# Gate rows and the row scale of a norm read back from DRAM, two copies on ScalarE, and other piece sizes of a maximum

### What does this kernel compute?

```python
# layer 0: u = reaction-diffusion step of x, as 4096 tokens of 256
logits = u @ w_gate.T                      # 8 experts
gates  = softmax of the top 2 logits, 0 for the other 6
x = x + sum_e gates[:, e] * (gelu(u @ w_fc[e].T) @ w_proj[e].T)
# layer 1: y = x @ W[subject].T + b[subject], flat = y
xn = (flat - mean) * rsqrt(var + 1e-5) * ln_scale + ln_bias
xa = xn @ attn_w.T + attn_b + flat
x = x + gelu((gelu(xa @ w1[e] + b1[e]) @ w2[e] + b2[e]) @ next_w.T + next_b)   # e by slice of 512 tokens
# layer 2 (not touched): scores = gate product of x; experts choose tokens by softmax(scores)
# layer 3, second product: h = silu(conv(...)), 1024 wide, quantised to 8 bits with
scale = 127.0 / jnp.clip(jnp.max(jnp.abs(h), axis=-1, keepdims=True), 1e-05)
```

### What does the change do?

In layers 0 and 1 the gates are no longer split into bf16 parts. They are turned in float32 (four transposes, now ahead of layer 1's first product in TensorE's order), copied by ScalarE to SBUF and stored to DRAM. For each expert a load then writes one row to all 128 partitions of one of three buffers (`gb`), and VectorE multiplies from there. The row scale `rstd` is stored to DRAM element by element and loaded back onto 128 partitions (`rbc`); `rdiag` and its product are gone. These transfers are issued by SyncE in one fixed order with the other loads and stores. The copies of `xr` and `pt` move from VectorE to ScalarE, and `sc` is turned by transposes instead of products. VectorE makes one split of weights (`lower_part(j, 0)`) ahead of the scaling by `rbc` instead of behind it. In layer 3 the pieces hold 2, 3 and 3 chunks.

```diff
-            def store(l):
+            def store_gates(n):
+                if not is_first(n):
+                    sp.wait_ge(hg_ready, PARTS * E * n)
+                sp.wait_ge(gt_ready, n + 1)
+                sp.dma_start(scratch["places"][bass.ds(n, 1), :, :, :].rearrange("o q e n -> e (o q) n"),
+                             gt[:, :].rearrange("e (q n) -> e q n", q=Q)).then_inc(gt_stored, 16)
+                sp.wait_ge(gt_stored, 16 * n + 16)
+            def spread_gate(n, e):
+                if e >= GR:
+                    sp.wait_ge(hg_ready, PARTS * (E * n + e - GR) + 1)
+                sp.dma_start(gb[:, e % GR, :].rearrange("p (q n) -> p q n", q=Q),
+                             scratch["places"][bass.ds(n, 1), :, e, :].to_broadcast([P, Q, S])).then_inc(gb_in[e % GR], 16)
+
+            def spread_scale(j):
+                sp.wait_ge(rstd_ready, j + 1)
+                row = scratch["places"][bass.ds(j, 1), 0, 0:2, :].rearrange("o e n -> o (e n)")
+                sp.dma_start(row.rearrange("o (i p) -> p (o i)", p=P), rstd[:], allow_slow_non_contiguous=True).then_inc(rstd_stored, 16)
+                if not is_first(j):
+                    sp.wait_ge(xs_ready, KD * j)
+                sp.wait_ge(rstd_stored, 16 * j + 16)
+                sp.dma_start(rbc[:], row.to_broadcast([P, N])).then_inc(rb_in, 16)
...
@@ -327,14 +351,28 @@
                     load_x(n + 1)
                 if j is not None:
                     load_biases(j)
+                if n is not None:
+                    store_gates(n)
+                    for e in range(GR):
+                        spread_gate(n, e)
                 if l is not None:
-                    store(l)
+                    store_x2(l)
+                if n is not None:
+                    for e in range(GR, GR + 3):
+                        spread_gate(n, e)
+                if j is not None:
+                    spread_scale(j)
+                if n is not None:
+                    for e in range(GR + 3, E):
+                        spread_gate(n, e)
+                if l is not None:
+                    store_probs(l)
                 if n is not None:
                     load_subjects(n)
                     load_expert(n)
 
             schedule(sp, body)
-            sp.wait_ge(pt_free, 16 * NP + 16)
...
@@ -423,6 +461,9 @@
                         nc.scalar.activation(og[:, o, :], bank[6 + o][:], ACT.Gelu, bias=next_b[:, o:o + 1]).then_inc(og_ready, 1)
+                if n is not None:
+                    act.wait_ge(gt_done, n + 1)
+                    nc.scalar.copy(gt[:], bank[3][0:E, :]).then_inc(gt_ready, 1)
                 if j is not None:
...
                         hidden0(n, e)
                     if j is not None:
                         upper_part(j, e - 2)
+                        if e == 2:
+                            if l is not None:
+                                act.wait_ge(x2_ready, KD * l + KD)
+                            nc.scalar.copy(xr[:], x1[:]).then_inc(xr_ready, 1)
                 if j is not None:
                     for o in range(KD):
                         act.wait_ge(xs_ready, KD * j + o + 1)
                         nc.scalar.activation(xn_part[:, 0, o, :], cen[:, o, :], ACT.Identity, bias=ln_bias[:, o:o + 1])
                         nc.scalar.activation(xn[:, o, :], cen[:, o, :], ACT.Identity, bias=ln_bias[:, o:o + 1]).then_inc(xn_ready, 1)
+                if l is not None:
+                    act.wait_ge(pt_done, l + 1)
+                    if not is_first(l):
+                        act.wait_ge(pt_free, 16 * l)
+                    nc.scalar.copy(pt[:], bank[6][0:E, :]).then_inc(pt_ready, 1)
                 for e in range(5, E):
                     if n is not None:
...
-                step(nc.vector.tensor_tensor(gates[:], pick[:, 0, :, :], pick[:, 1, :, :], ALU.add))
-                settle()
-                step(nc.vector.tensor_copy(gp[:, :, 0:E], gates[:]))
-                settle()
-                step(nc.vector.tensor_tensor(rest[:], gates[:], gp[:, :, 0:E], ALU.subtract))
-                settle()
-                step(nc.vector.tensor_copy(gp[:, :, E:2 * E], rest[:]))
-                settle()
-                step(nc.vector.tensor_tensor(rest[:], rest[:], gp[:, :, E:2 * E], ALU.subtract))
                 assert done[0] == STEPS
-                settle()
-                nc.vector.tensor_copy(gp[:, :, 2 * E:3 * E], rest[:]).then_inc(gp_ready, 1)
+                nc.vector.tensor_tensor(gates[:], pick[:, 0, :, :], pick[:, 1, :, :], ALU.add).then_inc(gp_ready, 1)
                 dve.wait_ge(h0_ready, E * n + e + 1)
-                dve.wait_ge(gb_done, E * n + e + 1)
-                nc.vector.tensor_tensor(hid0[:, e % 2, :], hid0[:, e % 2, :], bank[2][:], ALU.mult).then_inc(hg_ready, 1)
+                dve.wait_ge(gb_in[e % GR], 16 * (len(range(e % GR, E, GR)) * n + e // GR + 1))
+                nc.vector.tensor_tensor(hid0[:, e % 2, :], hid0[:, e % 2, :], gb[:, e % GR, :], ALU.mult).then_inc(hg_ready, 1)
                 dve.wait_ge(hg_ready, PARTS * (E * n + e) + 1)
...
                     nc.vector.tensor_tensor(sq[:, 0, :], sq[:, 0, :], sq[:, 1, :], ALU.add).then_inc(sq_ready, 1)
-                    if l is not None:
-                        dve.wait_ge(x2_ready, KD * l + KD)
-                    nc.vector.tensor_copy(xr[:], x1[:])
                 if n is not None:
...
                     dve.wait_ge(sstep, SST * l + 3)
                     nc.vector.tensor_tensor(sc[:], pe_[:], small[:, 6, :].unsqueeze(2).to_broadcast([P, TILES, E]),
                                             ALU.mult).then_inc(pr_ready, 1)
-                if j is not None:
-                    dve.wait_ge(rstd_ready, j + 1)
-                    nc.vector.tensor_tensor(rdiag[:], ident[:, :].unsqueeze(1).to_broadcast([P, TILES, P]),
-                                            rstd[:, :].unsqueeze(2).to_broadcast([P, TILES, P]), ALU.mult).then_inc(rdiag_ready, 1)
                 if n is not None:
                     mixed(3)
                 if j is not None:
-                    dve.wait_ge(rb_done, j + 1)
+                    lower_part(j, 0)
+                    dve.wait_ge(rb_in, 16 * j + 16)
                     for k in range(KD):
-                        nc.vector.scalar_tensor_tensor(cen[:, k, :], cen[:, k, :], ln_scale[:, k:k + 1], bank[3][:], ALU.mult,
+                        nc.vector.scalar_tensor_tensor(cen[:, k, :], cen[:, k, :], ln_scale[:, k:k + 1], rbc[:], ALU.mult,
                                                        ALU.mult).then_inc(xs_ready, 1)
-                    lower_part(j, 0)
                 if n is not None:
...
                     nc.vector.tensor_copy(parts[2], prest[:]).then_inc(sstep, 1)
-                    dve.wait_ge(pt_done, l + 1)
-                    dve.wait_ge(pt_free, 16 * l + 16)
-                    nc.vector.tensor_copy(pt[:], bank[6][0:E, :]).then_inc(pt_ready, 1)
                 if n is not None:
...
 
-            def gate0(n, e):
-                mm(bank[2][:], sel24[:, e, :], gt[:], True, True).then_inc(gb_done, 1)
-
             def expert0(n, e):
-                pe.wait_ge(hg_ready, PARTS * (E * n + e) + 1)
-                if e + 1 < E:
-                    gate0(n, e + 1)
                 pe.wait_ge(hg_ready, PARTS * (E * n + e) + 2)
...
@@ -817,6 +838,11 @@
                     for o in range(KD):
                         m = split_products(bank[6 + o][:], [(next_w[:, :, k * D + o * P:k * D + (o + 1) * P], eo_part[:, :, k, :]) for k in range(KD)])
                         m.then_inc(nx_done, 1)
+                if n is not None:
+                    pe.wait_ge(gp_ready, n + 1)
+                    for i in range(TILES):
+                        m = nc.tensor.transpose(bank[3][0:E, i * P:(i + 1) * P], gates[:, i, :], ident[:])
+                    m.then_inc(gt_done, 1)
...
                     m.then_inc(tt_done, 1)
-                if n is not None:
-                    pe.wait_ge(gp_ready, n + 1)
-                    gtp = bank[3][0:3 * E, 0:N // 2].bitcast(BF16)
-                    for i in range(TILES):
-                        m = nc.tensor.transpose(gtp[:, i * P:(i + 1) * P], gp[:, i, :], identb[:])
-                    m.then_inc(gt_done, 1)
@@ -846,14 +866,9 @@
                     for i in range(TILES):
                         m = mm(bank[2][:, i * (R + E):(i + 1) * (R + E)], tt[:, i * P:(i + 1) * P], turn_tt[:], True, True)
                     m.then_inc(sc_done, 1)
-                if n is not None:
-                    pe.wait_ge(gt_ready, n + 1)
-                    if l is not None:
-                        pe.wait_ge(ttt_ready, l + 1)
-                        pe.wait_ge(sd_ready, l + 1)
-                    gate0(n, 0)
                 if j is not None:
-
+                    if n is not None:
+                        pe.wait_ge(gt_ready, n + 1)
...
@@ -872,16 +887,13 @@
                     m.then_inc(var_done, 1)
```

(51 more changed lines are left out.)

### What does the profiler show before the change?

The page is one execution under the profiler, slowest core; times in us unless marked ns, Lnnn a source line. Parts: engine busy times, 40 slices in busy tenths (PEclk is TensorE's granted clock), DMA queues, the critical chain, the costliest instruction groups (busy, mean ns, idle before and its releaser), DMA issues. The chain is left out here.

```text
span 1394.7 us, 18985 instructions
## 1 busy us (share of the span) xinstructions
PE 1207.5 (87%) x6034; PEld 930.7 (67%) x6034; DVE 989.3 (71%) x1885; ACT 628.1 (45%) x1136; POOL 327.1 (23%) x282
## 2 busy tenths in 40 slices
PE   0989999999999999868369899999965999999984
PEld 0666767676767676646138688888864777777763
DVE  6768696969687877452586965555545789999885
ACT  1123434353524344433174445555643565655552
POOL 3121323223131413030315243333312111111000
PEclk9989999999999999968659999999987999999997
DMA  4321222121212020100202211111024222222100
GB/s 133 121 62 61 61 76 61 46 91 46 76 59 77 24 68 24 68 16 0 87 17 106 91 61 61 42 49 61 1 66 101 69 63 65 69 74 79 35 16 31
DMA packets 55593, 84.09 MB, mean 60 GB/s; under 512 B 13005, under 2 KB 45789, under 8 KB 51189
## 3 DMA queue, kind: packets, MB, share of 16 engines
q1 hardware_dynamic: 48608, 75.12, 17.6%
q10 hardware_dynamic: 6932, 8.30, 1.8%
HBM read 74.75 MB, written 8.65 MB: 60 GB/s over the span
## 5 line engine op out<-in xcount | busy, mean ns | idle before, releaser
L1462 DVE TENSOR_TENSOR hid_lo<-hid,hid_hi 128x512 fp32r<-128x512 f32 x128 | 94.5, 743 | 96.4 <-ACT hid_hi L1373 96.2
L1315 PE MATMUL bank<-w2hi,hid_hi 128*128 128x256 f32 x512 | 130.4, 287 | 4.3 <-ACT hid_hi L1373 4.3
L1957 PE MATMUL bank<-hc_part,taps 128*128 128x512 f32 x504 | 134.1, 411 | 0.0
L1372 ACT ACTIVATE hid<-bank 128x512 f32<-128x512 f32 x128 | 76.4, 597 | 127.7 <-PE bank L1298 127.7
L1315 PE MATMUL bank<-w2lo,hid_hi 128*128 128x256 f32 x512 | 128.8, 284 | 0.0
L413 ACT ACTIVATE hid<-bank 128x512 f32<-128x512 f32 x64 | 38.1, 596 | 190.8 <-PE bank L747 185.4
L747 PE MATMUL bank<-hg_part,wproj 128*128 128x512 f32 x384 | 114.8, 434 | 8.5 <-DVE hg_part L586 4.3
L1957 PEld LDWEIGHTS bank<-hc_part,taps 128*128 128x128 f32 x504 | 94.6, 193 | 23.6 <-issue 3.2
L1315 PEld LDWEIGHTS bank<-w2hi,hid_hi 128*128 128x128 f32 x512 | 98.2, 192 | 15.4 <-ACT hid_hi L1373 7.6
L747 PE MATMUL bank<-du_part,wfc 128*128 128x512 f32 x384 | 106.1, 418 | 0.3 <-DVE mean_r L603 0.3
L747 PE MATMUL bank<-xa_part,w 128*128 128x512 f32 x384 | 100.8, 402 | 4.5 <-DVE xa_part L723 4.2
(11 more groups left out here) (262 smaller groups left out, 2673.4 us busy)
## 6 DMA issues: line engine op xcount, KB each, us to landing
w1raw<-in_L_ffn_w SPq DMA_DIRECT2D x8, 1024.0 KB, 5.5
w2raw<-in_L_ffn_w SPq DMA_DIRECT2D x8, 1024.0 KB, 4.9
w1e<-in_L_ffn_w SPq DMA_DIRECT2D x8, 1024.0 KB, 4.8
w2e<-in_L_ffn_w SPq DMA_DIRECT2D x8, 1024.0 KB, 4.8
places_b<-places SPq DMA_DIRECT2D x32, 256.0 KB, 4.7
xc<-in_xp SPq DMA_DIRECT2D x32, 129.0 KB, 2.2
xu<-in_xp SPq DMA_DIRECT2D x32, 128.0 KB, 2.2
xd<-in_xp SPq DMA_DIRECT2D x32, 128.0 KB, 2.3
```

The costliest lines, as they stand in the source:

```text
L1315: nc.tensor.matmul(sums_of(place, i), hid_hi[:, g % 2, i * P:(i + 1) * P], wpart[:, c, :], start=c == 0 and i % 2 == 0 and wpart is w2hi, ...
L1372: nc.scalar.activation(hid[:, g % 2, :], bank[g % 2][:], ACT.Gelu_apprx_tanh)
L1462: nc.vector.tensor_tensor(hid_lo[:, g % 2, :], hid[:, g % 2, :], hid_hi[:, g % 2, :].bitcast(F32), ALU.subtract).then_inc(lo_ready, 1)
L1957: return nc.tensor.matmul(out, lhsT, rhs, start=start, stop=stop)
```

### How long did it take before?

| what | value |
|---|---|
| time, median of 3 runs | 1400.22 us (1399.88 to 1402.01) |
| profiled execution | 1396.55 us, span 1394.7 us |
| TensorE busy (PE) | 1207.5 us, 87% of the span |
| VectorE busy (DVE) | 989.3 us, 71% |
| ScalarE busy (ACT) | 628.1 us, 45% |
| GpSimd busy (POOL) | 327.1 us, 23% |
| PE busy from 331 us to 560 us (layers 0 and 1) | 220.15 of 229 us, granted clock 0.99 |
| DVE busy in the same stretch | 178.70 us |
| layer 3, DVE: one maximum over 4 chunks at 1183.51 us | 3.86 us |
| layer 3, DVE: one maximum over 2 chunks at 1188.13 us | 1.26 us |

### What was expected?

TensorE was taken to set the pace of layers 0 and 1. Near -26 us over seven bodies, +10 us at the ends and -3 us in layer 3 gave about -19 us: 1381 us, range 1364 to 1400.

### Did it help?

Run time went up by 3.8%.

The changed kernel takes 1451.93 us (median of 4 runs, 1450.35 to 1454.27) against 1400.05 us for the kernel before in the same measurement. The ratio is 1.0375, with a 95% interval of 1.0346 to 1.0405: 3.75% slower, 71 us above the forecast of 1381 us and outside its range. The profiled execution has a span of 1448.6 us.

The account below looks back on a forecast made before the run.

Parts of the forecast that it names:

- the row scale's store to DRAM: In layers 0 and 1, GpSimd's power 1.1 us, then issue and element-wise store of the row scale, 2.5 to 4 us.
- The chain: From variance to expert 4's product: 9 to 12.5 us against 12.1 us; gain about 1.5 us, not 4 us.
- The prediction's own opposite case: 512 four-byte writes land 4 us later, each body 2 us longer, about 1415 us; slower overall had chance 0.12.
- The gates' trip: Gates ready at 301.2, loaded back near 311, first used at 311.55 us: the trip just fits in a repeated body.
- the gate products that go: Eight TensorE products a body, 0.40 us each; 5 on the path, 1.5 us, plus 0.6 us before the first multiply.
- VectorE's diagonal: In each body the diagonal costs VectorE 2.55 us and its product stalls TensorE; both go with the change.
- The ends: First and last bodies of layers 0 and 1 have nothing to hide the round trips behind: +10 us.
- Layer 3: Two maxima of three chunks cost about the same as 3.86 plus 1.26 us, or up to 1 us less: -3 us.

### Why was the prediction wrong?

The change was forecast at 1381 us and faster; it took 1451.93 us against 1400.05 us.

**The main cause: the row scale's store to DRAM takes 8.2 to 10.9 us, and every body waits for it.** The prediction gave this store 2.5 to 4 us; that is the step that failed. The store moves 2 KB as 512 packets of 4 bytes. With the same values stored as 128 packets of 16 bytes it landed in 1.7 us at the median and the kernel took 1400.31 us; with the trip through DRAM taken out and the scale spread by a product on TensorE again the kernel took 1391.07 us. So the element-wise store alone is worth 51.6 us, and the whole trip 60.9 us (1451.93 - 1391.07). The page DMA: Bandwidth & Descriptors of the Trainium skill says in its rules for kernel authors that a non-contiguous last dimension becomes one descriptor per element and is to be rearranged; the trace agrees, with 3073 fewer packets under 512 bytes and 7 us less at the median once that was done.

**The chain was named rightly and mis-sized.** The row scale is needed by VectorE, which then multiplies for expert 4, and TensorE's product of expert 4 waits for that. The prediction set the way from the variance to this product at 9 to 12.5 us in place of 12.1 us. In the body shown above it took 17.0 us: 1.4 us to the store's issue, 8.2 us until the load could be issued, 4.8 us until VectorE could scale, 2.5 us for the scaling and the multiply and cast of expert 4. The terms other than the store lie at or just above what was assumed. The 12.1 us were also an unlucky choice of body: in five of the seven bodies of the kernel before it was 10.63 us, so that even the forecast chain gained nothing on the kernel before. With the store of 16-byte packets it was 11.5 us on average.

The prediction's own opposite case had the mechanism, a store that lands 4 us later than assumed with expert 4's multiply behind it. That came true (8.2 us and more for 2.5 to 4 us), but the case put its price at 2 us a body, and it was 7.0 us a body (79.9 for 72.9 us). Its time of 1415 us is not the sum of its own terms either: +14 us in seven bodies, +10 us at the ends and -3 us in layer 3 make 1421 us. None of the rows that the prediction rested on held a store of 4-byte elements; the nearest was a store of 128 KB in 1.7 us.

**What stands behind the wait costs too.** On average over the seven bodies the way to expert 4's product grew by 6.5 us (17.1 for 10.6 us). Another 1.4 us come right behind: from that product to the one with `attn_w` it is 4.9 us on average, before 3.5 us. The rest of a body is 0.9 us shorter, which makes the 7.0 us. In the body shown TensorE went on at a granted clock of 0.50, its lower level of 1.2 GHz, after standing for 6.6 us, and six products took 2.93 us where they take 1.65 us at full clock. The windows of the changed kernel's trace:

```profile
355.00:361.70 6.70, 0.11 (x2) 0.00 (x0) 2.44 (x4) 1.71 (x3) 0.30 (x1) 0.73 0.29 78
361.70:364.50 2.80, 2.77 (x7) 2.04 (x8) 2.79 (x2) 2.31 (x5) 2.80 (x2) 0.50 0.26 66
...
366.00:372.00 6.00, 6.00 (x26) 4.54 (x26) 5.86 (x11) 1.16 (x3) 0.00 (x0) 1.00 0.51 149
```

The fields are the window and its length, busy time (and count) of PE, PEld, DVE, ACT and POOL, then the granted clock, the DMA share and GB/s. The clock was 1.00 from 355 to 357 us, when TensorE had just stopped, and 0.50 from 359 us on, while it stood; it came back only with the work behind it. It had been low once before in this body, 0.57 from 351 to 353 us, behind waits of 1.1 us. In the changed kernel it is 0.50 at expert 4's product in all seven bodies. In the kernel before one of the seven has a low stretch in this part (0.58 from 327 to 329.5 us), and it is the body that takes 12.06 us in place of 10.63 us. The long wait is not needed for it: in the kernel with the store of 16-byte packets the six products took 2.93 us behind a wait of 2.68 us too.

**The gates' trip fits, as forecast, in a repeated body, but gains nothing.** The prediction counted 2.1 us a body for the gate products that go, and more for the copies and the row scale's work, 3.5 to 4 us in all. With gates by loads, copies on ScalarE and the layer 3 pieces, but the row scale by a product, a body took 72.6 us; before it was 72.9 us. Layers 0 and 1 are as long as before there: GpSimd's first work of layer 2 starts at 680.68 us, before at 679.92 us. That kernel's 1391.07 us and the 1392.61 us of the kernel before with the layer 3 pieces alone do not differ beyond their spread. Two things in the traces bear on it.

First, VectorE is as busy as TensorE in much of the stretch from the gates to expert 4: from 312 to 320 us of the trace before it was busy 7.79 of 8 us, TensorE 7.33 us. TensorE's waits in the kernel before, 100 us to 600 us (total, times, longest):

```profile
PE bank L747 <- DVE sc L638: 6.2, 6, 1.1
PE bank L747 <- DVE rdiag L676: 5.5, 6, 0.9
PE bank L747 <- DVE hg_part L586: 4.3, 7, 0.8
```

and in the kernel with gates by loads and the scale by a product:

```profile
PE bank L767 <- DVE hg_part L612: 30.5, 28, 1.6
PE bank L767 <- DVE rdiag L697: 8.0, 6, 1.4
```

TensorE's wait for the gated values rose from 4.3 to 30.5 us while its busy time fell by 30 us. This fits a kernel in which the gate products had filled time in which TensorE had to wait for VectorE anyway: "TensorE is busy 220 of 229 us" was read as "TensorE sets the pace", and some of that work was filler. No run takes the gate products alone away, so this is a reading of the waits and not shown by itself.

Second, the multiply by the gates has become slower at one place of a body. It took its gate row from PSUM before and takes it from SBUF now. In the kernel before it stands beside GpSimd's additions of image rows at expert 3, and in the kernel with the scale by a product as well:

```profile
324.88 0.68 DVE L584 TENSOR_TENSOR hid<-hid,bank 128x512 f32<-128x512 f32 x1
```

```profile
330.37 2.38 DVE L610 TENSOR_TENSOR hid<-hid,gb 128x512 f32<-128x512 f32 x1
```

That is 1.7 us more in six bodies, and from the variance to the product with `attn_w` it is 15.3 us there, where it was 14.3 us before in five of the seven bodies.

**VectorE's diagonal gave back little.** It was counted at its mean of 2.55 us. In the last body, without GpSimd's additions of image rows beside it, the same operation takes 0.69 us; in the repeated bodies 2.86 us. With the diagonal gone, expert 3's cast and subtraction stand beside those additions and take 2.48 and 2.27 us, where the cast takes 0.43 and the subtraction 0.69 us elsewhere. The slowdown was handed on, from one operation that TensorE waited 0.92 us for to two that it waits 1.09 and 1.10 us for.

**The ends.** The forecast was +10 us for the first and last bodies. The last has no layer 0 to cover the trip, and VectorE waited 12.60 us for the row scale there; from the last row scale to layer 2 it is 8.1 us more. The first multiply by a gate row waited 8.60 us for its load, and the first row scale comes 3.1 us later. Together 11 us, as forecast, but by luck: with the store of 16-byte packets, which landed in 1.7 us, less than the forecast assumed, the two ends cost 2.8 and 0.8 us. The slow store made the number come out.

**Layer 3 gained more than forecast.** -3 us was said, on the reading that two maxima of three chunks cost about as much as one of four and one of two, or up to 1 us less. With this line alone changed the kernel took 1392.61 us, 8.2 us less. A maximum over three chunks takes 1.91 us; the one over four chunks (3.8 us) was dear beyond its size, so the pair fell from 5.1 to 3.9 us in each of eight iterations, in a block that all of VectorE's later work of the iteration stands behind.

In sum: +49.0 us in seven bodies, +11.2 at the ends, +2.0 in layer 2 (not looked into) and -8.3 in layer 3 make the +53.9 us of span.

### What carries over to other kernels?

A small store is priced by its packets, not its bytes: count the contiguous runs on both sides before moving a few hundred values through DRAM, and let the reader undo the order with a strided access (here 0.8 us a body more on VectorE for 7 us less in the store). A wait placed in an engine's fixed order delays all that stands behind it, also work of other stages, and moving the wait can make it worse if a second engine has queued its own work on it. Ahead of taking work off the busiest engine, look at whether that work fills a wait, and at what the new place of an operand does to the engine that reads it. A stretch that a forecast rests on is read in several bodies, not in one.

### What did the runs show of the hardware?

- A store of a 128 x 4 float32 tile to 2 KB of DRAM took 8.2 to 10.9 us from issue to landing in 512 packets of 4 bytes, and 1.4 to 3.1 us in 128 packets of 16 bytes. Number and size of the packets changed together; which of the two counts was not separated.
- Loads that repeat 2 KB of DRAM on 128 partitions (256 KB): the 64 of the gate rows took 4.4 to 5.9 us, median 4.8 us, the eight of the row scale 3.1 to 4.8 us, median 4.2 us, beside a median of 2.6 us for the plain loads of 256 KB (`wc`) in the same kernel.
- VectorE's product of two SBUF operands, 128 x 512, took 0.69 us alone and 2.86 us beside GpSimd's additions; its cast 0.43 and 2.48 us. The multiply of expert 3 beside those additions took 0.68 us with one operand in PSUM and 2.38 us with both in SBUF. The GPSIMD Engine Reference of the Trainium skill, in its specifications, has the SBUF interfaces shared with VectorE, with contention for VectorE operations of two SBUF inputs; the diagonal's trace agrees (0.69 and 2.86 us).
- VectorE's maximum along a strided axis over 2, 3 and 4 chunks of 512 took 1.26, 1.92 and 3.81 us on average: 0.63 to 0.64 us a chunk up to three, and 0.95 us with four. No other engine's work was varied there, and why four are dearer stays open.
- VectorE's scaling with one operand read at a stride of four elements took 2.18 us for two where the dense pair takes 1.41 us.
